# Register loads of four entries, an addition into the ReLU buffer, one product per block and split loads and stores in a two-layer graph network kernel

**Trace summary.** The page is one execution under the profiler, slowest core; times in us unless marked ns, Lnnn a source line. Parts: engine busy times, 40 slices in busy tenths (PEclk is TensorE's granted clock), DMA queues, the critical chain, the costliest instruction groups (busy, mean ns, idle before and its releaser), DMA issues. The chain is left out here.

```text
span 5642.8 us, 110526 instructions
## 1 busy us (share of the span) xinstructions
PE 4310.5 (76%) x22798; PEld 3375.3 (60%) x22995; DVE 3639.4 (64%) x7931; ACT 3051.5 (54%) x4595; POOL 3829.5 (68%) x3495
## 2 busy tenths in 40 slices
PE   4878777777777777302999888888888888888886
PEld 4766666666666666202999845555555555555555
DVE  8954444444444444279999876666666666666664
ACT  4555555555555555104777646666666666666663
POOL 2457777777777777710999917777777777777772
PEclk9988888888888888656999989999999999999998
DMA  8765555555555544892000145555555555555556
GB/s 310 280 182 149 139 139 139 140 138 140 141 140 141 140 138 140 98 59 58 0 0 0 25 118 144 138 138 139 137 139 138 138 138 139 137 138 139 137 133 92
DMA packets 1194731, 722.22 MB, mean 128 GB/s; under 512 B 929322, under 2 KB 1012068, under 8 KB 1194572
## 3 DMA queue, kind: packets, MB, share of 16 engines
q1 hardware_dynamic: 838972, 332.57, 28.5%
q0 software_dynamic: 131616, 276.04, 17.3%
q10 hardware_dynamic: 224112, 113.25, 7.2%
HBM read 559.64 MB, written 161.88 MB: 128 GB/s over the span
## 5 line engine op out<-in xcount | busy, mean ns | idle before, releaser
L1021 POOL DMA_INDIRECT g_q<-q_d,g_aux x1664 | 1579.5, 949 | 749.4 <-issue 480.6
L558 POOL DMA_INDIRECT rec_d<-rec,place x1568 | 1530.2, 976 | 504.3 <-issue 475.9
L1308 PE MATMUL g_hp<-pw,g_mix 128*128 x3328 | 938.7, 405 | 356.9 <-issue 183.2
L1104 DVE TENSOR_TENSOR agg<-agg,g_ap 128x256 f32 x1664 | 696.1, 418 | 659.2 <-PE g_ap L1319 531.0
L669 PE MATMUL lk<-tab_sd,low 128*128 128x196 f32 x3136 | 1064.1, 427 | 0.0
L1308 PEld LDWEIGHTS g_hp<-pw,g_mix 128*128 128x128 f32 x3328 | 566.2, 189 | 720.1 <-issue 675.9
L1224 ACT ACTIVATE g_hid<-g_q 128x512 f32<-128x512 f32 x832 | 523.7, 629 | 843.5 <-DVE g_q L1093 836.0
L1319 PE MATMUL g_ap<-g_hid,g_oh 128*128 128x256 f32 x3328 | 900.2, 393 | 30.2 <-DVE agg L1104 9.5
L607 DVE TENSOR_REDUCE rank<-equal 128x4 f32<-128x512 bf16 x392 | 261.9, 684 | 1021.0 <-ACT equal L535 1011.0
L666 PE MATMUL lk<-mask,hx 122*128 122x245 bf16 x1568 | 484.4, 309 | 430.2 <-ACT low L524 430.2
L535 ACT ACTIVATE equal<-rk,minus_two 128x512 bf16<-128x512 f32 x392 | 261.0, 685 | 963.0 <-DMA rec_d<-rec,place 574.0
(11 more groups left out here) (231 smaller groups left out, 5472.1 us busy)
## 6 DMA issues: line engine op xcount, KB each, us to landing
low_row<-rows_d SPq DMA_DIRECT2D x392, 256.0 KB
g_ea<-rec_d SPq DMA_DIRECT2D x208, 256.0 KB
rec<-in_ea ACTq DMA_DIRECT2D x196, 256.0 KB
rec_d<-pad ACTq DMA_DIRECT2D x49, 936.0 KB, 3.8
hx_row<-rows_d SPq DMA_DIRECT2D x392, 98.0 KB
g_lrow<-low_row_d SPq DMA_DIRECT2D x208, 128.0 KB
g_q<-q_d,g_aux POOLq DMA_INDIRECT x1664
rec_d<-rec,place POOLq DMA_INDIRECT x1568
```

The source lines that it names most:

```text
L558: pool.indirect_dma_start(rec_d, bass.IndirectOffsetOnAxis(ap=place[0:n, at, j:j + 1], axis=0), rec[0:n, at, j, :], None).then_inc(s_sc[at ...
L1021: pool.indirect_dma_start(qg[:, par, j, :], None, q_d, bass.IndirectOffsetOnAxis(ap=aux[:, par, j, F_IDX - F_LOW:REC - F_LOW].bitcast(I32) ...
L1104: v.tensor_tensor(to, to, ap[j // 2 % 2][:, j % 2 * HID:(j % 2 + 1) * HID], ALU.add).then_inc(s_agg, 1)
L1308: mm = pe.matmul(hp[u][:, k * HID:(k + 1) * HID], mix[:, par, 2 * u + k, :], pw[:, bass.ds(b[k], 1), :].rearrange("p o f -> p (o f)"), sta ...
```

**Old kernel.**

| | before |
|---|---|
| time, median of 3 runs | 5645.37 us (5644.05 to 5650.53) |
| the profiled execution: its time, its span | 5644.63 us, 5642.8 us |
| busy: TensorE, VectorE, ScalarE, GpSimd | 76%, 64%, 54%, 68% |
| 3200 to 5300 us (edge stage after 3400): TensorE, VectorE, ScalarE, GpSimd busy | 1733.2, 1447.7, 1254.7, 1438.5 of 2100 us, clock 0.99 |
| mean of one VectorE addition of q (`g_q`), of one sum (`agg`) in the edge stage | 684 ns, 418 ns |
| four VectorE one-hots (`g_oh`), one merged row | 0.87 us |
| mean of one gather (GpSimd, `g_q`), 1664 of them | 949 ns |
| VectorE in the node stage: addition for `pw` (49), x plus b2 (49) | 694 ns, 350 ns |

**Reference program.**

```python
# layer 0: attention over edges, 4 heads of 32 channels
h = (h @ W).reshape(N, 4, 32)
alpha = leaky_relu(s_src[row] + s_dst[col], 0.2)
m = maximum(segment_max(alpha, row), 0)
ex = exp(alpha - m[row])
denom = segment_sum(ex, row) + (E - deg)[:, None] * exp(-m)
x = x + segment_sum((ex / denom[row])[:, :, None] * h[col], col) + bias
# layer 1: an MLP on each edge, summed by its row
h = maximum(layernorm(x), 0)
msg = concatenate([h[row], h[col], edge_attr])        # 128 + 128 + 64
x = x + segment_sum(relu(msg @ W1 + b1) @ W2 + b2, row)
```

**Change tried.**

- Block numbers: one call loads four entries into registers where four loads of one stood, on TensorE (ahead of each second step) and on VectorE (at steps 0 and 2); `blk` has four entries more, VectorE's row of it is shifted by one, and the lists are built row by row.
- Edge stage: VectorE adds into `hid` and not into `qg`, after the sum that read `hid` last; ReLU works in place; a gather waits for the addition and not for ReLU.
- Node stage: p comes from one product on 128 rows, and VectorE moves it with two additions of 64 x 256 where one of 64 x 512 stood; q has four buffers and not two; VectorE adds the bias to the first chunk itself and waits for GpSimd's chunks one by one.
- First stage: VectorE begins without the flat destinations; the first two groups' lists are loaded in the middle of the stores.
- Output stage: x is loaded in five parts, W2 is loaded earlier, and the output is stored in six parts.

```diff
...
-                s_ev, s_hs = sem("product_moved"), sem("h_row_stored")
+                s_ev, s_hs, s_flatd = sem("product_moved"), sem("h_row_stored"), sem("flat_destinations_loaded")
...
-                    sp.dma_start(flat_i[:, 1, :], dst_t.rearrange("(p c) -> p c", p=P)).then_inc(s_flat, 16)
+                    sp.dma_start(flat_i[:, 1, :], dst_t.rearrange("(p c) -> p c", p=P)).then_inc(s_flatd, 16)
...
-                    with sp.Fori(0, NB) as it:
+                    with sp.Fori(0, NB // 2) as it:
                         store(it)
                     sp.wait_ge(s_rowst, 16)
+                    for g in range(2):
+                        sp.wait_ge(s_ps[g], 16)
+                        load_group(sp, g, g)
+                    with sp.Fori(NB // 2, NB) as it:
+                        store(it)
                     for k in range(FOUR):
                         sp.wait_ge(s_ps[k], 16 * NB)
-                    load_group(sp, 0, 0)
-                    load_group(sp, 1, 1)
...
-                    for k in range(4):
-                        ins = v.tensor_scalar(blk[:, k * part4:(k + 1) * part4], bp[k][0:HALF_ROW + 1, 0:part4], float(NBK - 1),
-                                              None, ALU.min)
+                    link(v.memset(blk[:, :], 0))
+                    for row_at, to in ((0, 0), (HALF_ROW, 1)):
+                        for k in range(4):
+                            ins = v.tensor_scalar(blk[row_at:row_at + 1, to + k * part4:to + (k + 1) * part4],
+                                                  bp[k][row_at:row_at + 1, 0:part4], float(NBK - 1), None, ALU.min)
...
-                for bs in chunk:
+                for bs in chunk[1:]:
                     pool.tensor_tensor(x2[:, bs, :], x2[:, bs, :], row(bias_b[:, :], P, bs.stop - bs.start, D), ALU.add).then_inc(s_xb0, 1)
-                pool.wait_ge(s_qs[0], 16 * (NB - NB // 2))
-                pool.wait_ge(s_qs[1], 16 * (NB // 2))
+                for k in range(4):
+                    pool.wait_ge(s_qs[k], 16 * len(range(k, NB, 4)))
...
                         if j % 2 == 0 and not first(g, 2):
-                            pool.wait_ge(s_hid, (g - 2) * PG + (j // 2 + 1))
+                            pool.wait_ge(s_pre, (g - 2) * PG + (j // 2 + 1))
...
+                link = Chain(v, s_nc)
+                v.wait_ge(s_x, 16)
+                v.wait_ge(s_par, 64)
+                link(v.tensor_tensor(x2[:, chunk[0], :], x2[:, chunk[0], :], row(bias_b[:, :], P, SIZES[0], D), ALU.add))
                 v.wait_ge(d_acc, NGS)
                 v.tensor_copy(wgt[:, :, :].rearrange("p h a -> p (h a)"), acc[:, 0:HEADS * NB]).then_inc(s_wg, 1)
                 v.wait_ge(s_wg, 1)
                 v.wait_ge(s_hh, 16)
-                v.wait_ge(s_xb0, NC)
-                link = Chain(v, s_nc)
...
+                        if c:
+                            v.wait_ge(s_xb0, c)
...
                         v.wait_ge(s_p, b + 1)
-                        v.tensor_tensor(pw[ED:P, 2 * b:2 * b + 2, :], pp[b % 2][ED:P, :].rearrange("p (s f) -> p s f", s=2),
-                                        row(b1_b[ED:P, :], BLK, 2, HID), ALU.add).then_inc(s_pm, 1)
+                        for k in range(2):
+                            at = slice(k * BLK, (k + 1) * BLK)
+                            ins = v.tensor_tensor(pw[ED:P, 2 * b + k, :], pp[b % 2][at, 0:HID], b1_b[at, :], ALU.add)
+                        ins.then_inc(s_pm, 1)
...
                     v.wait_ge(s_hp, g * PG + (u + 1))
-                    v.tensor_tensor(qg[:, par, 2 * u:2 * u + 2, :], hp[u][:, :].rearrange("p (k f) -> p k f", k=2),
+                    if not first(g):
+                        v.wait_ge(s_ap, (g - 1) * PG + (u + 1))
+                    v.tensor_tensor(hid[:, u, :, :], hp[u][:, :].rearrange("p (k f) -> p k f", k=2),
                                     qg[:, par, 2 * u:2 * u + 2, :], ALU.add).then_inc(s_pre, 1)
 
-                def node_block(g, j):
-                    return v.value_load(blk[HALF_ROW:HALF_ROW + 1, bass.ds(g * G + j, 1)], min_val=0, max_val=NB - 1)
+                def node_blocks(at, n=4):
+                    _, bs = nc.values_load_multi_w_load_instructions(
+                        blk[HALF_ROW:HALF_ROW + 1, bass.ds(at + 1, n)], engines=(mybir.EngineType.DVE,), min_val=0, max_val=NB - 1,
+                        skip_runtime_bounds_check_because="the softmax stage keeps every entry below the number of blocks")
+                    return bs
...
                         sums = [(g, j) if j >= 0 else (g - 1, G + j) for j in (2 * u - 5, 2 * u - 4) if j >= 0 or not first(g)]
-                        bs = [node_block(*at) for at in sums]
+                        if u == 2 or u == 0 and not first(g):
+                            four = node_blocks(g * G + (2 * u - 5))
+                        bs = four[2 * (u % 2):2 * (u % 2) + 2][2 - len(sums):] if sums else []
...
-                for j in range(3, G):
-                    collect(NGS - 1, j, node_block(NGS - 1, j))
+                for j, b in enumerate(node_blocks(NGS * G - 5) + node_blocks(NGS * G - 1, 1), 3):
+                    collect(NGS - 1, j, b)
...
-                        if b >= 2:
-                            act.wait_ge(s_qs[b % 2], b // 2 * 16)
-                        act.activation(qrow[:, b % 2, :], qp[b % 2][:, 0:HID], ACT.Copy).then_inc(s_qm, 1)
+                        if b >= 4:
+                            act.wait_ge(s_qs[b % 4], b // 4 * 16)
+                        act.activation(qrow[:, b % 4, :], qp[b % 2][:, 0:HID], ACT.Copy).then_inc(s_qm, 1)
...
                     for u in range(PG):
-                        if not first(g):
-                            act.wait_ge(s_ap, (g - 1) * PG + (u + 1))
                         act.wait_ge(s_pre, g * PG + (u + 1))
-                        act.activation(hid[:, u, :, :], qg[:, par, 2 * u:2 * u + 2, :], ACT.Relu).then_inc(s_hid, 1)
+                        act.activation(hid[:, u, :, :], hid[:, u, :, :], ACT.Relu).then_inc(s_hid, 1)
...
                         pe.wait_ge(s_pm, b - 1)
-                    for k in range(2):
-                        mm = pe.matmul(pp[b % 2][ED:P, k * HID:(k + 1) * HID], hT[:, b % 2, k * BLK:(k + 1) * BLK], w1[:, 0, :],
-                                       start=True, stop=True)
-                    mm.then_inc(s_p, 1)
+                    pe.matmul(pp[b % 2][:, 0:HID], hT[:, b % 2, :], w1[:, 0, :], start=True, stop=True).then_inc(s_p, 1)
...
-                    return [pe.value_load(blk[0:1, bass.ds(g * G + 2 * u + k, 1)], min_val=0, max_val=NBK - 1) for k in range(2)]
+                    _, bs = nc.values_load_multi_w_load_instructions(
+                        blk[0:1, bass.ds(g * G + 2 * u, 4)], engines=(mybir.EngineType.PE,), min_val=0, max_val=NBK - 1,
+                        skip_runtime_bounds_check_because="the softmax stage keeps every entry below the number of blocks")
+                    return bs
...
                     for u in range(PG):
+                        if u % 2 == 0:
+                            four = blocks_of(g, u)
                         if u == PG - 1:
                             summed(g, par, 0, begin=first(g))
                         elif not first(g):
                             summed(g - 1, 1 - par, u + 1, begin=first(g - 1))
-                        hidden(g, par, u, blocks_of(g, u))
+                        hidden(g, par, u, four[2 * (u % 2):2 * (u % 2) + 2])
...
-            w2 = sb("w2", [P, 2, D], F32, ctx)
             aT = sb("aT", [P, DEEP, 2, P], F32, ctx)
             tp = [pb(f"o_tp{k}", ctx) for k in range(DEEP)]
             op = [pb(f"o_op{k}", ctx) for k in range(4)]
-            s_in, s_op, s_x, s_o = sem("o_inputs"), sem("o_product"), sem("o_row_ready"), sem("o_stored")
+            parts, stores = (0, 4, 12, 24, 36, NB), (0, 18, 32, 41, 46, NODES // P)
+            s_in = [sem(f"o_rows_loaded{k}") for k in range(len(parts) - 1)]
+            s_op, s_x, s_o = sem("o_product"), sem("o_row_ready"), sem("o_stored")
             s_t, s_aT = sem("o_turned"), sem("o_aT_ready")
             block = ctx.enter_context(nc.Block())
-            full_b, half_b = NODES // P, NB // 2
+            full_b = NODES // P
 
             @block.sync
             def _(sp):
-                sp.dma_start(w2[:, :, :], W2.rearrange("(s p) d -> p s d", p=P)).then_inc(s_in, 16)
-                sp.dma_start(x2[:, :, :], x2_d.rearrange("(b p) d -> p b d", p=P)).then_inc(s_in, 16)
-                sp.wait_ge(s_x, half_b)
-                sp.dma_start(out[0:half_b * P, :].rearrange("(b p) d -> p b d", p=P), x2[:, 0:half_b, :]).then_inc(s_o, 16)
+                rows_of = lambda a, lo, hi: a[lo * P:hi * P, :].rearrange("(b p) d -> p b d", p=P)
+                for k in range(len(parts) - 1):
+                    sp.dma_start(x2[:, parts[k]:parts[k + 1], :], rows_of(x2_d, parts[k], parts[k + 1])).then_inc(s_in[k], 16)
```

(27 more changed lines are left out.)

**After the run.** Change in run time: -2.4%.

| | before | after |
|---|---|---|
| time, median | 5647.11 us (5642.94 to 5650.53, 8 runs) | 5512.0 us (5509.72 to 5515.38, 8 runs) |
| ratio to before, 95% interval | | 0.9762, 0.9751 to 0.9773 |
| span of the profiled execution | 5642.8 us | 5511.9 us |

What follows compares the result with a forecast made beforehand. The prediction took GpSimd's gathers as the next bound, at about 10.0 us a group, and expected 10.2. Its terms, -83 - 8 - 12 - 3 - 7 + 4 = -109 us, gave 5536 us, range 5500 to 5605.

Steps and rivals of the forecast that it cites:

- the cause of the gaps: Edge stage: two register loads ahead of a sum leave 0.76 us idle on VectorE, eight up to 3.0 us a group.
- the next bound: Edge stage: GpSimd's eight gathers, 10.2 us at most, keep the period from falling below about 10.0 us; 10.2 expected.
- The reason given for the period before: Edge stage: VectorE full with 7.8 us of work and up to 3.0 us of loads per 10.59 us group; TensorE idles.
- terms outside the edge stage: Bias wait -8, output stage -12, node stage -3, early first lists -7, list of blocks +4 us.
- the rival of the prediction: Edge stage: four-register load takes as long as four, delaying TensorE's second sums; period +0.3 us, 5680 us; slower had chance 0.07.
- the earlier release of the gather buffer: Edge stage: takes a part of GpSimd's waits for buffer and list, 0.62 us a group.
- VectorE's wait for GpSimd's addition of the bias: Outside the edge stage: VectorE's 10.6 us behind that addition go mostly, about -8 us.
- its buffers and products: Node stage: four q buffers and one product fewer per block, nearly eaten by VectorE's second addition, -3 us.
- the wait for x: Ahead of the output stage: of the 14 us TensorE waits for all rows, some 9 go.
- the last stores: Output stage: shorter last stores save 3 us.
- the first two groups' lists: First stage: loading the first lists early gives about -7 us.
- The list of blocks: Outside the edge stage: the list of blocks costs +4 us.

**Why the prediction was right, and where it was not.**

The prediction was 5536 us with 5500 to 5605 as its range; 5512.0 us was measured. The direction, the cause of the gaps and the next bound were right. The reason given for the period before was only half of it, and most terms outside the edge stage had the wrong size.

**Main cause, shown.** VectorE and TensorE loaded each tile's block number into a register with an instruction of its own, eight a group of eight tiles on each. With one load of four, without the bounds check, in place of four, and nothing else changed in the kernel before but the list that they read, it took 5540.28 us, 0.9796 of before, where the whole change has 0.9762; with single loads put back on both engines in the kernel after it took 5623.55 us, 0.9946. The period of a group went from 10.55 to 10.00 us. Over 208 groups that is 114 us.

**The next bound, shown.** The prediction put GpSimd next, at 10.0 to 10.2 us a group, and expected 10.2, which saves 83 us. GpSimd's eight gathers, 0.95 us each and 0.30 us behind each, fill the period of 10.00 us wholly; the 0.33 us behind each that the prediction took held longer waits of the kernel before. From the first to the last gather 98.9 us were saved. With two of the eight gathers left out, the period fell to 8.85 us and the kernel to 5261.32 us.

**The step that failed: that VectorE's own loads made the period.** The prediction said that VectorE was full by itself, with 7.8 us of work and up to 3.0 us for eight loads. VectorE was full. From 3800 to 4800 us of the kernel before it was busy for 687.45 us and idle for 299.6 us in front of its sums, at 94.75 groups (758 gathers by eight) 7.26 and 3.16 us a group. The 7.8 us were too many, because the records of back-to-back operations overlap. But its own loads do not reach the 10.55 us: with single loads on VectorE alone the kernel took 5527.01 us and a group 10.05 us (7.14 of work and 2.91 of gaps); with single loads on TensorE alone 5515.05 us and 10.00 us, which is GpSimd's bound. Only the two together cost 104 us.

The trace shows where TensorE's loads enter. TensorE's product comes late behind its own loads (83.6 us of the 1000 before products stand as "issue" in the kernel before, 94.1 with single loads back on both engines, none with them on VectorE alone), VectorE's addition waits for the product, and VectorE's loads behind the addition start late in turn. In the kernel before 96 of 381 additions, about one in each group, started within 0.1 us of the end of their product, and with single loads back on both engines 95 of 382; with single loads on VectorE alone none of 398 did, the nearest 0.76 us behind. That this wait makes up the whole 0.5 us a group is argued, and how long the two engines' chain is with GpSimd out of the way was not tried.

**What the gaps were, and why one load of four is nearly free.** The profile puts most of VectorE's gaps down to TensorE's sum. By the timelines of the kernel before, that sum had ended at 5.12 us past 4000, 0.95 us ahead of VectorE's:

```profile
4004.09 1.03 PE L1319 MATMUL g_ap<-g_hid,g_oh 128*128 128x256 f32 x4
```

```profile
4004.29 0.69 DVE L1093 TENSOR_TENSOR g_q<-g_hp,g_q 128x512 f32<-128x512 f32 x1
4006.07 0.42 DVE L1104 TENSOR_TENSOR agg<-agg,g_ap 128x256 f32 x1 [1.09 <-PE g_ap L1319]
```

So it was for each of the sums behind an addition from 3800 to 4800 us: TensorE's had ended 0.38 us or more before. What VectorE did in these gaps stands in the trace as instructions of its sequencer, in this order:

```
before: g_q addition; register operation; TENSOR_LOAD blk; check and two register operations;
        TENSOR_LOAD blk; register operation and check; agg sum
after:  g_hid addition; register operation; TENSOR_LOAD blk; agg sum        (each second step, no load in the others)
```

Their lengths (shortest/median/longest, ns) in the kernel before, and of the load of four in the kernel after:

```profile
L1097 DVEq FUSED_REGOPS  x1513: 57/93/190, 3800.7 to 4799.8; - x190
L1097 DVEq TENSOR_LOAD <-blk x757: 298/304/346, 3800.8 to 4799.9; - x190
L1097 DVEq SEQ_ASSERT  x756: 23/23/33, 3801.3 to 4798.8; - x189
```

```profile
L1114 DVEq TENSOR_LOAD <-blk x200: 339/344/357, 3804.2 to 4799.5; - x100
```

A load of four took 0.34 us where a load of one took 0.30 us, so the rival of the prediction, that it takes as long as four, does not hold. With the register operations and the bounds check around it a single load occupied 0.71 us (4001.53 to 4002.24 us in the kernel before), eight of them 5.7 us a group; a load of four, without the check, occupied about 0.5 us (4004.07 to 4004.57 us in the kernel after). It starts with an addition of 0.69 us and is over before that ends, so the sums follow with no gap. Of the 4.7 us a group that went from VectorE's sequencer, the loads themselves are 1.7 us (8 x 0.30 less 2 x 0.34), and the rest, 3 us, is the check and the register operations. So more of it lies in what stood around the loads than in their number. No run separates the two, such as four values loaded at once with the check, or singly without it. The Trainium skill, page "DMA: Bandwidth & Descriptors", section "Latency and other measured facts", gives a floor of about 600 ns for a `tensor_load`; this trace does not agree, with 0.30 us.

**The addition into the second buffer: no effect, shown.** The prediction let the earlier release of the gather buffer take a part of GpSimd's waits. With the addition put back into the gather buffer the kernel took 5519.74 us, 0.9761 of before, the same as the whole change. GpSimd's waits for its buffer and its list, 0.62 us a group before, came from the slow period: once GpSimd is the bound, the buffer is free within 0.3 us of its coming in both forms.

**Given back at the end of the edge stage.** 208 x 0.55 us is 114 us, but first to last gather shrank by 98.9. In the last groups the additions wait for gathered rows in both kernels; the last 25 intervals between additions took 5464.11 - 5371.20 = 92.9 us after and 5573.83 - 5495.15 = 78.7 us before. That is 14 us longer, where the two periods would have made it 3 us shorter. Additions of the kernel after, near the end:

```profile
5457.51 0.69 DVE L1110 TENSOR_TENSOR g_hid<-g_hp,g_q 128x512 f32<-128x512 f32 x1 [2.25 <-DMA g_q<-q_d,g_aux]
...
5460.84 0.69 DVE L1110 TENSOR_TENSOR g_hid<-g_hp,g_q 128x512 f32<-128x512 f32 x1 [1.67 <-DMA g_q<-q_d,g_aux]
...
5464.11 0.69 DVE L1110 TENSOR_TENSOR g_hid<-g_hp,g_q 128x512 f32<-128x512 f32 x1 [1.62 <-DMA g_q<-q_d,g_aux]
```

3.3 us a pair is 13 us a group. GpSimd itself waits there up to 13.4 us for a list, and did so for up to 12.4 us in the kernel before. DMA moves 89 GB/s from 5370 to 5460 us where it moved 145 from 5300 to 5370, at 81% against 57% busy; in the kernel before it was 93 GB/s at 86% from 5490 to 5570 us, so the end is slow in both. Before, the gathers were ahead by up to two groups when they reached this end, and a kernel bound by them has no such lead: that this is the reason for the 14 us is argued. The slots there are padding that all name one row; that this makes the gathers slow is argued too, not tried.

**The other terms, from the two traces.** Their sum came out near with wrong parts, which is luck: -26 us forecast, -32 us in the spans, and with single loads on both engines the rest of the change still made the kernel faster by 0.0054 of 5647 us, 30 us.

- VectorE's wait for GpSimd's addition of the bias: -8 forecast. The wait of 10.6 us is gone, and VectorE is in its node stage 10.6 us earlier from the first scatter on. But its first two operations there took 3.52 and 3.92 us where they took 0.82 each before, and the fourth 2.42 where it took 0.17, beside GpSimd's remaining chunks: 8 us given back, so some 3 us are left of this term. The node stage still gained 3.3 us as a whole, so the rest of it gained about 11, where 3 were forecast for its buffers and products. Which of its changes did that was not tried.
- Output stage: -12 forecast, of which 9 for the wait for x and 3 for the last stores; -24.1 us from the last gather to the end (34.0 + 45.0 against 16.2 + 38.7). Of these, 4.4 us belong to the edge stage, whose last sum ended 17.5 us after the last gather before and 13.1 us after it now. From there to VectorE's first addition of the output stage it took 16.5 us before and 3.16 us after, 13.4 us less, as TensorE's wait of 14.0 us for all of x is gone. From VectorE's last addition to the end it took 8.9 us before and 2.8 us after, with smaller last stores.
- First stage: -7 forecast, +6.0 measured, the wrong sign. VectorE began its histograms 5.7 us earlier (46.39 against 52.05 us), yet its second round of stores began at 69.64 us against 68.11. The -7 us were forecast for the first two groups' lists, moved into the middle of the stores. They held up the queue that stores: 9.6 us passed between the end of its last store before them and its first after. The stage's stores ended later by 11 us, and the lists, which no longer had to be loaded behind them, gave back only a part of that:

```profile
188.85 0.75 SPq L249 DMA_DIRECT2D h_d<-hrow  x1
189.87 2.06 SPq L180 DMA_DIRECT2D hx_row<-rows_d  x4
...
198.00 0.87 SPq L183 DMA_DIRECT2D pre_in<-pre_d  x1
199.21 2.60 SPq L247 DMA_DIRECT2D pre_d<-src_i  x4
```

- The list of blocks, +4 forecast: from the first scatter to the last stages before the node stage the two kernels agree within 0.5 us, so it costs nothing that is seen.

**What to carry to other kernels.**

Gaps in front of an engine's instructions that the profile puts down to another engine, though that engine had ended earlier, are to be looked up in the program: register loads, bounds checks and register operations show there as idle time only. Load several values with one instruction, under an operation that is running anyway, leave out the check where the values are known to be in range, and when two engines feed each other, shortening either may be enough. Before a gain is sized, find the engine that has no slack once the gaps are gone, here GpSimd with 8 x 1.25 us of gathers, because it sets the new time and also takes away the lead that hid a slow end.

**What the runs showed of the hardware.**

- A load of one register from SBUF took 0.30 us on VectorE and on TensorE, a load of four 0.34 and 0.33 us, and a single load with its bounds check and register operations occupied VectorE's sequencer for 0.71 us.
- A gather of 128 rows on GpSimd keeps to 1.25 us (0.95 busy and 0.30 behind it) in all kernels measured here, whether GpSimd is the bound or not.
- GpSimd's first addition of the bias, 128 x 1024, stood as 558.02 us in the kernel after, and 128 x 640 as 552.16 us in the kernel before, while VectorE worked without a pause beside it. They ended at 3230.85 and 3223.47 us, 2.2 and 1.4 us after VectorE's last operation before its first pause. And VectorE's operations of 128 x 640 took 3.52 and 3.92 us beside GpSimd's later chunks, of 3.4 to 4.0 us each, and 0.82 us without them. The Trainium skill, page "SBUF — State Buffer", section "SBUF: two separate sides", says that a VectorE operation with two inputs in SBUF and a GpSimd operation that reads SBUF exclude each other for a whole instruction; both rows agree with it. Timelines of the kernel after, GpSimd's and VectorE's, and of VectorE before:

```profile
2672.83 558.02 POOL L1018 TENSOR_TENSOR agg<-agg,g_hid 128x1024 f32<-128x1024 f32 x1 [249.00 <-DMA g_q<-in_W]
```

```profile
3231.38 3.52 DVE L1065 TENSOR_TENSOR agg<-agg,wgt 128x640 f32<-128x640 f32 x1
3234.94 3.92 DVE L1070 TENSOR_TENSOR agg<-agg 128x640 f32<-128x640 f32 x1
```

```profile
3236.88 0.82 DVE L1057 TENSOR_TENSOR agg<-agg 128x640 f32<-128x640 f32 x1
```
